# A recurrence whose state is written to a dense ring of four steps, and whose values are made two steps at a time

### What does this kernel compute?

```python
def cell(h, x):                          # 64 x 256 state, 32 steps
    gi = x @ W_ih + b_ih
    gh = h @ W_hh + b_hh
    i_r, i_z, i_n = jnp.split(gi, 3, axis=-1)
    h_r, h_z, h_n = jnp.split(gh, 3, axis=-1)
    r = jax.nn.sigmoid(i_r + h_r)
    z = jax.nn.sigmoid(i_z + h_z)
    n = jnp.tanh(i_n + r * h_n)
    h_new = (1.0 - z) * n + z * h
    return (h_new, h_new)
_, hs = jax.lax.scan(cell, initial_state, xs)
...
q = (x @ Wq.T).reshape(B, T, H, hd)      # x: all states, 16 heads of 128
k = (x @ Wk.T).reshape(B, T, H, hd)
v = (x @ Wv.T).reshape(B, T, H, hd)
...
# meanwhile, independent of the states: weights of the last feed-forward part
for s in SHRINKS:                        # 16 scales, per block of 64 weights
    scale = base * jnp.asarray(s, dtype=w.dtype)
    deq = jnp.clip(jnp.round(wb / scale), -QMAX, QMAX) * scale
    err = jnp.sum((deq - wb) ** 2, axis=-1, keepdims=True)
    ...
```

### Which lines change?

A ring `h_pair` in blocks 5 to 8 of `probs_t` holds the states of four steps, as two pairs; within a pair the two states of 64 sequences lie side by side for each half of the features, so that a pair is a dense 128-column operand. ScalarE copies the turned state there. `hidden_part` reads the state from the ring, and `value_tile` makes one product with 128 columns of the pair where it made two with 64. GpSimd copies each state from the ring to `h_all` (the last state ScalarE writes there itself), its other work being laid out around these copies. ScalarE waits for the store of the state four steps back before it writes over it. GpSimd clears `probs_t` only after the last value product. The counter `gain_on` is folded into `bias_on`.

```diff
+        h_pair = probs_t[:, 5:9, :].rearrange("p (r k) n -> p r k n", k=KD)
...
+        def state_of(t):
+            return h_pair[:, t // 2 % 2, :, t % 2 * B:(t % 2 + 1) * B]
...
                 for k in range(KD):
-                    h = h_all[:, k, :, t - 1] if t else taps[:, k, :]
+                    h = state_of(t - 1)[:, k, :] if t else taps[:, k, :]
...
                 for k in parts:
-                    for j in range(2):
-                        mm = pe.matmul(bank(4 + n)[j * B:(j + 1) * B, :], h_all[:, k, :, 2 * pair + j],
-                                       w_big[:, 2, k * H * HD + n * 512:k * H * HD + (n + 1) * 512],
-                                       start=(k == 0), stop=(k == KD - 1))
+                    mm = pe.matmul(bank(4 + n), h_pair[:, pair % 2, k, :],
+                                   w_big[:, 2, k * H * HD + n * 512:k * H * HD + (n + 1) * 512],
+                                   start=(k == 0), stop=(k == KD - 1))
...
             pe.wait_ge(h_kept.sem, T)
+            pe.wait_ge(h_stored.sem, T - 1)
...
                 act.wait_ge(h_turned.sem, t + 1)
-                act.activation(h_all[:, :, :, t], bank(2)[:, t % 2 * P:(t % 2 + 1) * P].rearrange("p (k b) -> p k b", k=KD),
-                               ACT.Copy).then_inc(h_kept.sem, 1)
+                turned = bank(2)[:, t % 2 * P:(t % 2 + 1) * P].rearrange("p (k b) -> p k b", k=KD)
+                if t >= 4:
+                    act.wait_ge(h_stored.sem, t - 3)
+                if t == T - 1:
+                    act.activation(h_all[:, :, :, t], turned, ACT.Copy)
+                act.activation(state_of(t), turned, ACT.Copy).then_inc(h_kept.sem, 1)
...
-            for q in range(3):
-                times_base(q)
-            for q in range(3, PIECES):
-                times_scale(q - 3)
-                if q >= late:
-                    pool.wait_ge(hid_sum.sem, (q - late + 1) * PC // B + 1)
-                times_base(q)
-            times_scale(PIECES - 3)
+            times_base(0)
+            for t in range(T - 1):
+                pool.wait_ge(h_kept.sem, t + 1)
+                h_stored.raised_by(pool.tensor_copy(h_all[:, :, :, t], state_of(t)))
+                if t % NG == 0 and t >= 2 * NG:
+                    times_scale(t // NG - 2)
+                if t % NG == 1 and t // NG < PIECES - 1:
+                    q = t // NG + 1
+                    if q >= late:
+                        pool.wait_ge(hid_sum.sem, (q - late + 1) * PC // B + 1)
+                    times_base(q)
...
             pool.wait_ge(h_on.sem, T)
+            pool.wait_ge(v_sum.sem, V_TILES * T // 2)
             pool.memset(probs_t[:], 0.0).then_inc(pads_on.sem, 1)
```

More of the change, by code:

```diff
@@ L317, in layers @@
         rms_step = tally("rms_step", 10)
-        soft_step, gain_on = tally("soft_step", 7), tally("gain_on", 0)
+        soft_step, h_stored = tally("soft_step", 7), tally("h_stored", 0)
         wo_sum, x1_on, x1_turned, xt_on, conv_on, y_turned, ytok_on, yq_on, yq_turned, yqt_on, gu_sum, sil_on, hid_on, \
@@ L1340, in keep_qk @@
                         if n == 1:
-                            act.wait_ge(gain_on.sem, 1)
+                            act.wait_ge(bias_on.sem, 3)
                             act.wait_ge(rest_based.sem, 1)
@@ L2133, in _ @@
                     dve.wait_ge(const_in, 16 * 5)
-                    gain_on.raised_by(dve.tensor_scalar(cols[:, GK0:GK0 + 1], cols[:, GK0:GK0 + 1], cols[:, GK0 + 1:GK0 + 2],
+                    bias_on.raised_by(dve.tensor_scalar(cols[:, GK0:GK0 + 1], cols[:, GK0:GK0 + 1], cols[:, GK0 + 1:GK0 + 2],
                                                         HD ** -0.5, ALU.mult, ALU.mult))
```

### What does the profiler show before the change?

One profiled execution on the slowest core, in us unless ns is written; L12 is line 12 of the kernel. 1 busy time (PEld: TensorE's weight loads), 2 busy tenths in 40 slices (PEclk: granted clock), 3 DMA queues, 4 the chain that ended last, 5 costly groups with the idle time before them and its releaser, 6 DMA issues.

```text
span 1326.0 us, 25676 instructions
## 1 busy us (share of the span) xinstructions
PE 1280.0 (97%) x9746; PEld 938.9 (71%) x9746; DVE 1137.2 (86%) x2937; ACT 808.8 (61%) x1592; POOL 85.1 (6%) x88
## 2 busy tenths in 40 slices
PE   5999999999999999999999889999999999999998
PEld 2444444688878888888888666766777878787867
DVE  3799999889989898898989799689898888889885
ACT  3999999865656565666665864645455545545223
POOL 0000000101020101010102000000000000000000
PEclk9999999999999999999999999999999999999999
DMA  9433333531111020202030411100000000000000
GB/s 377 134 80 77 73 99 92 159 101 49 35 40 51 31 69 13 81 1 81 1 128 14 162 30 43 33 8 17 1 24 1 25 1 25 9 9 9 9 1 24
DMA packets 26536, 73.56 MB, mean 55 GB/s; under 512 B 3992, under 2 KB 5156, under 8 KB 25136
## 3 DMA queue, kind: packets, MB, share of 16 engines
q1 hardware_dynamic: 25840, 70.97, 17.2%
q10 hardware_dynamic: 576, 0.98, 0.2%
HBM read 49.13 MB, written 22.81 MB: 54 GB/s over the span
## 4 chain that ended last, share of the span: by engine, by line
PE 57%; DVE 30%; ACT 8%; issue 3%; DMA 1%; SPq 0%; DVEq 0%; ACTq 0%
DVE work L1919 10%; PE psum L1021 8%; PE psum L990 7%; PE psum L599 6%; PE psum L766 4%; PE psum L1035 4%; PE psum L1063 4%; PE psum L646 3%; PE psum L570 2%; PE psum L579 2%; PE psum L1002 2%; PE psum L936 2%; PE psum L698 1%; PE psum L1015 1%; PE psum L970 1%
## 5 line engine op out<-in xcount | busy, mean ns | idle before, releaser
L646 PE MATMUL psum<-h_all,w_big 128*128 128x256 f32 x1024 | 235.2, 382 | 1.3 <-ACT work L1352 1.2
L646 PEld LDWEIGHTS psum<-h_all,w_big 128*128 128x128 f32 x1024 | 190.1, 190 | 32.4 <-issue 5.7
L1919 DVE SCALAR_TENSOR_TENSOR work<-work,taps 128x240 f32<-128x240 f32 (+28 forms) x518 | 139.9, 345 | 0.0
L599 PE MATMUL psum<-w_big,h_all 128*64 128x512 f32 x512 | 121.1, 595 | 0.0
L990 PE MATMUL psum<-work,w_big 128*128 128x256 f32 x512 | 118.3, 380 | 1.2 <-DVE work L2526 0.8
L766 PE MATMUL psum<-w_big,gru_mem 128*128 128x256 f32 x512 | 113.6, 379 | 0.5 <-ACT gru_mem L1398 0.5
L1021 PE MATMUL psum<-w_big 128*128 128x256 f32 x448 | 106.9, 388 | 2.6 <-ACT w_big L1659 2.6
L766 PEld LDWEIGHTS psum<-w_big,gru_mem 128*128 128x128 f32 x512 | 96.9, 190 | 14.7 <-ACT gru_mem L1398 0.6
L990 PEld LDWEIGHTS psum<-work,w_big 128*128 128x128 f32 x512 | 95.9, 190 | 14.6 <-DVE work L2526 1.2
L1021 PEld LDWEIGHTS psum<-w_big 128*128 128x128 f32 x448 | 84.1, 192 | 22.4 <-issue 6.7
L2534 DVE TENSOR_TENSOR gru_mem<-psum,trig 128x256 f32<-128x256 f32 x128 | 53.7, 419 | 33.8 <-PE psum L990 30.0
(11 more groups left out here) (360 smaller groups left out, 2558.8 us busy)
## 6 DMA issues: line engine op xcount, KB each, us to landing
value_rows<-w_emb SPq DMA_DIRECT2D x128, 128.0 KB, 2.3
work<-value_rows SPq DMA_DIRECT2D x16, 1024.0 KB, 5.9
w_big<-in_Wq SPq DMA_DIRECT2D x2, 2048.0 KB, 16.6
w_big<-in_Wo SPq DMA_DIRECT2D x2, 2048.0 KB, 21.7
out<-w_big SPq DMA_DIRECT2D x15, 256.0 KB, 2.1
x_res<-out SPq DMA_DIRECT2D x15, 256.0 KB, 2.8
w_big<-in_Wv SPq DMA_DIRECT2D x1, 2048.0 KB, 17.7
w_big<-in_Wk SPq DMA_DIRECT2D x1, 2048.0 KB, 23.9
```

The lines of the kernel that those rows point to most:

```text
L599: mm = pe.matmul(bank(4 + n)[j * B:(j + 1) * B, :], h_all[:, k, :, 2 * pair + j], w_big[:, 2, k * H * HD + n * 512:k * H * HD + (n + 1) * ...
L646: mm = pe.matmul(bank(n % 2)[:, o * TA:(o + 1) * TA], w_big[:, s, k * H * HD + at:k * H * HD + at + HD], h_all[:, k, bass.ds(i * BA, BA), ...
L1919: ins = dve.scalar_tensor_tensor(dst[:, :, lag:], src[:, :, :T - lag], tap, dst[:, :, lag:], ALU.mult, ALU.add)
```

### How long did it take before?

| | before |
|---|---|
| device time, median of 3 | 1325.4 us |
| the profiled execution, its own time | 1327.78 us |
| span of the profiled execution | 1326.0 us |
| PE busy (TensorE, products) | 1280.0 us, 97% |
| PEld busy (TensorE, weight loads) | 938.9 us, 71% |
| DVE busy (VectorE) | 1137.2 us, 86% |
| ACT busy (ScalarE) | 808.8 us, 61% |
| POOL busy (GpSimd) | 85.1 us, 6% |
| the chain of work that ended last | PE 57%, DVE 30%, ACT 8%, issue 3%, DMA 1% |

### What did the forecast say?

No single link bounds a step: TensorE, VectorE and ScalarE are nearly full, the state's round trip and filler balanced. 1325.4 - 3 (recurrence) + 0.5 (second copy and later clearing) = 1322.9 us, range 1317 to 1328 us.

### Did it help?

Run time went up by 1.4%.

| | before | after |
|---|---|---|
| device time, median | 1326.8 us (5 runs, 1324.17 to 1328.56) | 1345.77 us (5 runs, 1343.0 to 1345.96) |
| ratio after/before, 95% interval | | 1.0137, 1.0127 to 1.0148 |
| span of the profiled execution | 1326.0 us | 1344.2 us |
| PE / PEld busy | 1280.0 / 938.9 us | 1296.0 / 922.1 us |
| DVE / ACT / POOL busy | 1137.2 / 808.8 / 85.1 us | 1140.7 / 809.6 / 103.5 us |

A forecast was written before the change was run, and what follows sets the result against it.

The forecast's parts named there:

- four value products of 128 columns in a step: Recurrence, TensorE: 128-column value products instead of pairs of 64-column ones, 0.458 against 0.473 us, saving 0.06 us a step at most.
- The wait of 0.78 us for VectorE ahead of each turn's load: Recurrence: TensorE's loads wait 0.78 us a step for the new state, so some of the shorter round trip is usable.
- the shorter round trip: Recurrence, state's path: at most 0.24 us shorter per step, less 0.04 for a ScalarE wait; counted 0.1 in 31 steps, 3 us.
- The later clearing of `probs_t`: GpSimd's clearing of the padding after the recurrence: costs up to 0.5 us together with the last state's second copy.
- the last state's second copy: The last state is copied a second time: costs up to 0.5 us together with the later clearing.
- The rival named: Recurrence: GpSimd's 31 strided copies slow VectorE's error sums, 0.2 us a step, 6 us, 1331 us; slower by over 0.2%: 0.14.

### Why was the prediction wrong?

The prediction was 1322.9 us, in a range of 1317 to 1328 us, with faster the likeliest and slower at 0.14; the kernel took 1345.77 us, 19 us more than before. The main cause is TensorE's change between 64- and 128-column products. In a step of the recurrence TensorE now changes from products of 64 columns to the 128-column values and back twice, at 0.35 us for each there-and-back measured alone, 0.7 us in a step. Before, the turn of the state (`turn_state`) waited for VectorE, and a step took 6.91 us in the mean, of which TensorE had some 0.2 us to spare (the quickest steps took about 6.73 us); now TensorE needs 7.41 us in each. Thirty steps make 15.2 us. Shown: with the value products alone put back to two halves, ring and copies kept, the kernel took 1330.56 us and a step 6.88 us; with nothing but 128-column value products, over a constant, put into the kernel before, it took 1343.7 us.

Point by point:

- That four value products of 128 columns in a step save up to 0.06 us: the step that failed. They cost 0.50 us in each step. The price of a 128-column product was read from a stage where only such products follow one another, 0.458 us over 512 elements against 0.473 for two halves. By themselves both take 0.43 us per record of the profile, so next to no difference was right. (The sum also took records for products: each of these products stands in the profile as two records, so there are eight in a step, and its own figures give 0.12 us.) What it lacked was the neighbours: the turn, the state's product and the input's product stay at 64 columns, and where they meet the values, the weight loads no longer run ahead. The kernel before held a hint. Behind its last 64-column values the first 128-column load waited 0.75 us with "issue" as its reason, and started 0.36 us after the state that it needed was stored (at 233.65 + 0.40 = 234.05 us), when the value matmuls ahead had streamed:

```profile
233.43 1.05 PE L599 MATMUL psum<-w_big,h_all 128*64 128x512 f32 x4
233.65 0.40 ACT L1314 ACTIVATE h_all<-psum 128x128 f32<-128x128 f32 x1 [0.15 <-PE psum L586]
...
234.41 3.32 PEld L646 LDWEIGHTS psum<-h_all,w_big 128*128 128x128 f32 x16 [0.75 <-issue]
```

- The wait of 0.78 us for VectorE ahead of each turn's load was taken as room that a shorter round trip could use. Most of it is no time lost: in a step of 6.73 us before the change that load waited 0.50 us, and its matmul still started as soon as the values ahead were through. What is left, 6.91 - 6.73 = 0.18 us a step in the mean, was TensorE's slack. The change spent it and 0.50 us more.
- That the shorter round trip gives 0.1 us in each of 31 steps: failed too. The copy shrank by 0.12 us and the load by 0.06, as predicted, yet with the values in halves and only the ring's blocks cleared late the kernel took 1326.53 us, 0.9999 times the one before. The state's product (`hidden_part`) stays behind four value matmuls that stream meanwhile (1.08 us after the turn, 1.10 before), and ScalarE's following instruction starts 0.17 us after the copy's start instead of 0.19. A duration was counted as if it were the distance to the next start.
- The later clearing of `probs_t` was priced, without a row, at up to 0.5 us together with the last state's second copy. It cost 4 us: with all but the ring's blocks cleared early the changed kernel took 1341.41 us, 4.4 us less. The clearing of 2.06 us falls on four tensor_scalar of VectorE, the longest of which takes 2115 ns instead of 419; the first softmax comes 2.3 us late, TensorE idles for 2.45 us and then runs for 5 us at a mean granted clock of 0.66, between its levels 2.4 GHz (1.00) and 1.2 GHz (0.50), which costs about 1.7 us more. With the clearing split it idled 0.50 us there and the clock stayed at 1.00. What counts is not only whether the padding is ready in time, which it was, but what runs beside the clearing.
- The rival named, GpSimd's copies slowing VectorE at 0.2 us a step, was the wrong one: with the copies in place and both causes removed nothing is lost. There the copies fall beside VectorE's long error sum (1745 ns with and without them) and take 0.41 us each. In the changed kernel, whose turn comes later in the step, they fall beside its products with two inputs in SBUF, and both stretch: the copies to 0.62 us, the products from 551 to up to 566 ns. For four of these in a step that is at most 0.06 us, and VectorE, which no longer sets the pace, has room for it.

The first softmax's delay agrees with the Trainium skill, "SBUF — State Buffer", section "Who interferes with whom": VectorE and GpSimd share a pair of ports that is locked for a whole instruction, and tensor_scalar is among the operations that can need it; the row that shows it here is the tensor_scalar of 2115 ns beside a memset of 2061 ns.

The cost of the change of shape agrees with the Trainium skill, "TensorEngine Tiling (Array Packing)", section "Key Properties": "Changing tiling mode (not just tile) drains the TensorE". The price, 0.35 us there and back with 512-element products, is this case's. That a drain is behind it is the Trainium skill's explanation; the runs show the waits and the price.

### What carries over to other kernels?

Price a matmul with its neighbours. Two half-width products side by side took as long here as one of full width, so joining them wins nothing, and if products of the other width stand between, each there-and-back costs loads that aren't hidden; either all products of a tight loop change shape or none. Look for waits of weight loads put down to "issue" where two shapes meet.

Count a shortened instruction by what starts earlier behind it, not by its own duration. And when a buffer gets a second use, judge its later clearing by what VectorE does at that moment.

### What did the runs show of the hardware that was not expected?

- Weight loads after a 128-column float32 product over 512 elements wait 0.76 us if they are of 64 columns, 0.24 if they are of 128; there and back 0.35 us, with nothing else running.
- Two 64-column products side by side take as long as one 128-column product, 0.86 us over 512 elements.
- A GpSimd memset of 2.06 us stretched one tensor_scalar of VectorE from 0.42 to 2.12 us. GpSimd's strided copies of 128 elements left VectorE's error sums as long as they were (1745 ns) and took 0.41 us; beside VectorE's products with two inputs in SBUF they took 0.62 us, and those up to 566 ns in the mean instead of 551.
- ScalarE's copy with elements 128 bytes apart takes 399 ns against 279 ns dense, but the instruction behind it starts only 0.02 us later.
- TensorE idle for 2.45 us ran on at a mean granted clock of 0.66 for 5 us (16 matmuls in 5.41 us); idle for 0.50 us in the same place it stayed at 1.00 (3.72 us).
